# Query and key parts of both attention layers passed through DRAM in the order dimension, head

**Trace summary.** The page is one execution under the profiler, slowest core; times in us unless marked ns, Lnnn a source line. Parts: engine busy times, 40 slices in busy tenths (PEclk is TensorE's granted clock), DMA queues, the critical chain, the costliest instruction groups (busy, mean ns, idle before and its releaser), DMA issues.

```text
span 682.2 us, 11468 instructions
## 1 busy us (share of the span) xinstructions
PE 620.6 (91%) x4452; PEld 478.6 (70%) x4452; DVE 394.6 (58%) x764; ACT 311.8 (46%) x613; POOL 162.3 (24%) x130
## 2 busy tenths in 40 slices
PE   7669889799969889997999998999999999999995
PEld 3548666558547577675698986888788777879862
DVE  1685446742577435653601288656867878778624
ACT  1646442443213333035433376656666655657620
POOL 1008620031000220000100002444444433445411
PEclk9988899899989999999999999899999999999999
DMA  7810012002540404582004301000000000000000
GB/s 271 287 62 2 2 36 89 1 1 62 152 128 19 108 25 133 161 236 52 0 1 112 74 1 61 2 0 1 1 1 1 2 1 31 1 2 1 1 1 31
DMA packets 48084, 36.73 MB, mean 54 GB/s; under 512 B 21408, under 2 KB 38560, under 8 KB 48032
## 3 DMA queue, kind: packets, MB, share of 16 engines
q1 hardware_dynamic: 48032, 36.01, 17.9%
HBM read 31.80 MB, written 4.19 MB: 53 GB/s over the span
## 4 chain that ended last, share of the span: by engine, by line
PE 74%; DVE 12%; ACT 8%; issue 4%; POOL 1%; DMA 0%; POOLq 0%; ACTq 0%; SPq 0%; DVEq 0%
PE psum L1319 15%; PE psum L1602 5%; PE psum L1569 4%; PE psum L1325 4%; PE psum L1327 4%; PE psum L1326 4%; PE psum L1339 3%; PE psum L1397 3%; PE psum L1404 3%; PE psum L1587 3%; PE psum L1428 3%; PE psum L1588 2%; PE psum L1558 2%; PE psum L1589 2%; PE psum L1559 2%
## 5 line engine op out<-in xcount | busy, mean ns | idle before, releaser
L713 POOL TENSOR_TENSOR att<-att,xrden 128x768 f32<-128x768 f32 x64 | 94.0, 1468 | 190.9 <-DVE xrden L1022 190.9
L1139 ACT ACTIVATE att<-psum 128x1536 f32<-128x1536 f32 x32 | 46.4, 1451 | 81.0 <-PE psum L1408 81.0
L1014 DVE TENSOR_REDUCE xnb<-psum 128x1 f32<-128x768 f32 x64 | 61.1, 954 | 24.8 <-PE psum L1560 24.7
L726 POOL TENSOR_TENSOR stats<-stats,powers 128x1 f32<-128x1 f32 x24 | 16.3, 679 | 224.7 <-DVE stats L745 224.7
L1404 PE MATMUL psum<-att 96*128 96x256 bf16 (+1 forms) x256 | 59.3, 249 | 4.6 <-ACT att L1139 3.6
L1280 ACT ACTIVATE att<-psum,xnb 128x768 f32<-128x768 f32 x64 | 57.9, 904 | 11.7 <-DVE xnb L1014 11.6
L1406 PE MATMUL psum<-npartT,tables 96*128 96x256 bf16 (+1 forms) x256 | 57.3, 246 | 0.0
L1569 PE MATMUL psum<-identf,att 128*128 128x128 f32 x384 | 53.3, 275 | 3.7 <-DVE wxqlow_b L1031 3.6
L1397 PE MATMUL psum<-att 96*128 96x128 bf16 (+1 forms) x256 | 43.4, 259 | 8.3 <-DVE nmax L863 8.1
L1408 PE MATMUL psum<-tables 128*128 128x128 bf16 x256 | 50.7, 221 | 0.0
L1290 ACT ACTIVATE end<-psum 128x512 fp32r<-128x512 f32 x64 | 27.9, 488 | 45.3 <-PE psum L1569 45.0
(11 more groups left out here) (216 smaller groups left out, 1516.7 us busy)
## 6 DMA issues: line engine op xcount, KB each, us to landing
att<-feats SPq DMA_DIRECT2D x96, 64.0 KB, 2.4
feats<-att SPq DMA_DIRECT2D x24, 128.0 KB, 2.1
wts<-in_wxq SPq DMA_DIRECT2D x16, 144.0 KB, 2.6
wts<-in_wxo SPq DMA_DIRECT2D x4, 576.0 KB, 8.0
wts<-in_ctx SPq DMA_DIRECT2D x1, 2048.0 KB, 10.0
wts<-in_wo SPq DMA_DIRECT2D x2, 1024.0 KB, 9.8
wts<-in_wf SPq DMA_DIRECT2D x2, 1024.0 KB, 9.9
wts<-in_ctxT SPq DMA_DIRECT2D x1, 2048.0 KB, 9.1
```

Source lines behind the costliest of these rows:

```text
L713: nc.gpsimd.tensor_tensor(v, v, xrden[:, u % 4:u % 4 + 1].to_broadcast([P, KEYS]), ALU.mult).then_inc(xnorm_ready, 1)
L1014: V.tensor_reduce(xnb[:, u % 4:u % 4 + 1], ps[:, 0:KEYS], AX.X, ALU.max, negate=True).then_inc(xnb_ready, 1)
```

**Old kernel.**

| | before |
|---|---|
| median of 3 runs | 686.61 us |
| the profiled execution: time, span | 684.1 us, 682.2 us |
| PE busy | 620.6 us (91%) |
| DVE busy | 394.6 us (58%) |
| ACT busy | 311.8 us (46%) |
| POOL busy | 162.3 us (24%) |
| hardware DMA queue | 48032 packets, 36.01 MB |
| chain that ended last | PE 74%, DVE 12%, ACT 8%, issue 4% |

**Reference program.**

```python
# layer 0: 32 query heads, 8 key heads, 16 dimensions a head, rotary
qkv = einsum('bsd,od->bso', x, w_qkv)
q, k = apply_rope(q), apply_rope(k)
k, v = repeat(k, 4), repeat(v, 4)
scores = where(causal, q @ k.T / 4, min)
out = softmax(scores) @ v
# layer 1: 32 query heads, 32 key heads, 16 dimensions, biases, no rotary
q, k, v = x @ Wq.T + bq, x @ Wk.T + bk, x @ Wv.T + bv
scores = where(causal, q @ k.T / 4, -inf)
out = softmax(scores) @ v
```

**Modification.** Layer 0 drops the parts by token and the transposes by head. Rotary results of all four tiles are kept, in the order chunk, dimension, head (eight heads a chunk). Per batch three "turn" steps transpose the five 128-column chunks of queries and keys in f32; ScalarE and VectorE split the turned tile into three bf16 parts; SyncE stores each part to DRAM and loads the stacks. Because dimension is now outside head, one partition of a stack reads 8 heads x 256 tokens x 2 bytes, 4 KB in one piece. Layer 1 stores in the same order, which its projection gives once GpSimd has permuted the columns of Wq and Wk in eight copies, one beside each layer-0 probs step of the second batch. A layer-1 chunk takes six loads in place of twelve. Each load covers query and key together. Loads of x, wo0, wf0 and others are issued behind the first batch's stacks, wq1 and wk1 behind the second's. All the weaving numbers of these stages are new.

```diff
+HC = P // HD
+UNITS = ((0, DC), (1, 2), (3,))

+    first = weave([("proj", 0, 0), ("proj", 0, 1), ("rope", 0, 0), ("rope", 0, 1)] + turned(0)
+                  + [("rope", 0, 2), ("rope", 0, 3)] + turned(1), [("proj", 0, 2), ("proj", 0, 3)], AFTER["first"])
+    s = weave(first, peaks(0) + ready(0), AFTER["start"])
+    attend = weave(work(0) + work(1) + flush(), peaks(1) + ready(1) + peaks(2) + ready(2), AFTER["ahead0"])

 # SyncE, layer 0
+            def load0_pair(b, part):
+                sp.wait_ge(stored0[part][0], 16 * (b + 1))
+                for s in range(PARTS):
+                    if max(Q_PART[s], K_PART[s]) == part:
...
+                        src = bass.AP(src.tensor, src.offset, [[HC * SEQ, HD], [between * P * SEQ, 2], [1, HC * SEQ]])
...
+                        sp.dma_start(dst, src).then_inc(stacked0[b][0], 16)

 # SyncE, layer 1
-                    filled(sp, ("probs", b, 1 - b, 2 * c + 1))
-                for which, stack in enumerate((qstack, kstack)):
-                    src = feats_out[b, c, part, :, which, :].rearrange("(h d) t -> d h t", d=HD)
-                    for s in slots[part][which]:
-                        sp.dma_start(stack[s * HD:(s + 1) * HD, c * 8:(c + 1) * 8, :], src).then_inc(stacked[c], 16)
+                    filled(sp, ("probs", b, 1 - b, NG - 1 if b == 0 and c >= 2 else 2 * c + 1))
+                for s in range(PARTS):
+                    if max(Q_PART[s], K_PART[s]) == part:
...
+                        src = bass.AP(src.tensor, src.offset, [[HC * SEQ, HD], [between, 2], [1, HC * SEQ]])
+                        dst = stack[s * HD:(s + 1) * HD, :, c * HC:(c + 1) * HC, :].rearrange("p w h t -> p w (h t)")
+                        sp.dma_start(dst, src).then_inc(stacked[c], 16)

 # GpSimd
+                if st[:3] == ("probs", 0, 1):
...
+                    nc.gpsimd.tensor_copy((wq1, wk1)[i][:, kc, :].rearrange("p (c d h) -> p c d h", d=HD, h=HC),
+                                          wraw[:, i, kc, :].rearrange("p (c h d) -> p c d h", d=HD, h=HC)
+                                          ).then_inc(weights_turned, 1)

 # VectorE
-                            V.tensor_tensor(v, v, tok[:, :, 0, :], ALU.subtract).then_inc(rest1_ready, 1)
...
-                            V.tensor_tensor(tok[:, :, third, :], v, tok[:, :, second, :],
-                                            ALU.subtract).then_inc(tok_ready, 1)
+                    release(V.tensor_tensor(rest0[:, n % 2, 0:hi - lo, :],
+                                            ps[:, 0:(hi - lo) * SEQ].rearrange("p (c t) -> p c t", t=SEQ),
+                                            feats0[:, b, 0, lo:hi, :], ALU.subtract), st)
...
+                    V.tensor_tensor(feats0[:, b, 2, lo:hi, :], rest0[:, n % 2, 0:hi - lo, :], feats0[:, b, 1, lo:hi, :],
+                                    ALU.subtract).then_inc(turn_low, 1)

 # TensorE
-                        for h in range(n):
-                            ins = nc.tensor.transpose(ps[0:STK, h * P:(h + 1) * P],
-                                                      tok[:, tl, h0 + h, :, :].rearrange("p s d -> p (s d)"), identb[:, :])
+                    for i, c in enumerate(UNITS[j]):
+                        for tl in range(TB):
+                            at = i * SEQ + tl * P
+                            ins = nc.tensor.transpose(ps[:, at:at + P], heads_of(TB * b + tl)[:, c * P:(c + 1) * P], identf[:, :])
```

More of the change, by code:

```diff
@@ L74 @@
 AFTER = {
[L75 to L80, removed]
[3 rows of a table removed]
+        "first": [10, 11],
+        "start": [12, 13, 14, 16, 16, 19],
+        "ahead0": [0, 1, 3, 5, 6, 6, 8, 9, 10, 12, 12, 16],
+        "ctxq": [2, 6, 6, 13, 14, 14, 15, 16],
+        "ahead": [1, 4, 6, 7, 7, 7, 18, 18, 18, 18, 18, 18, 19, 20, 22, 23, 23, 24, 34, 34, 35, 35, 35, 35, 35,
+        36, 37, 39, 39, 42],
+        "batch": [1, 1, 2, 3, 3, 3, 3, 6, 7, 9, 9, 12, 12, 13, 15, 15, 16, 16, 16, 16, 16, 17, 19, 20, 20, 20,
[3 rows of a table added]
         "queries": [2, 4, 4, 4],
@@ L168, in project, with turned @@
                 ("projv", t0), ("qklow", b, 3), ("projv", t1)]
[L170 to L176, removed]
+    def turned(b):
+        return [("turn", b, 0), ("turnlow", b, 0), ("turn", b, 1), ("turnlow", b, 1), ("turn", b, 2), ("turnlow", b, 2)]
+    first = weave([("proj", 0, 0), ("proj", 0, 1), ("rope", 0, 0), ("rope", 0, 1)] + turned(0)
+                  + [("rope", 0, 2), ("rope", 0, 3)] + turned(1), [("proj", 0, 2), ("proj", 0, 3)], AFTER["first"])
+    s = weave(first, peaks(0) + ready(0), AFTER["start"])
+    attend = weave(work(0) + work(1) + flush(), peaks(1) + ready(1) + peaks(2) + ready(2), AFTER["ahead0"])
     s += weave(attend, [("ctxq", b, c) for b in range(B) for c in range(DC)], AFTER["ctxq"])
@@ L260, in plan_psum @@
             take(st, "B" if st[2] > 0 else "A")
-        elif k == "stack":
-            for part in STACK_PARTS:
-                take(st + part, "O0" if st[2:4] == (0, 0) and part[0] == "k" else "R")
         elif k == "peak":
@@ L269, in plan_psum @@
             take(st, "B")
-        elif k in ("qk", "projv", "peakT", "values", "attnT", "out", "ctxsum", "quantT", "quantmm", "xT",
+        elif k in ("turn", "qk", "projv", "peakT", "values", "attnT", "out", "ctxsum", "quantT", "quantmm", "xT",
                    "ctxK", "ctxV", "latK", "latV", "xq"):
@@ L300, in plan_psum @@
             assert k in ("wsplit", "csplit", "wqsplit", "rope", "shift", "ksplit", "vsplit", "qsplit", "xexp", "xout",
-                         "xbar", "ffnb", "quant", "norm", "split1", "split2", "qklow", "gate", "ctxq"), k
+                         "xbar", "ffnb", "quant", "norm", "turnlow", "qklow", "gate", "ctxq"), k
     return place
@@ L445, in decoder_kernel @@
         ctx_quant = sem("ctx_quant")
[L446 to L449, removed]
+        weights_turned = sem("weights_turned")
+        turn_high, turn_mid, turn_low = sem("turn_high"), sem("turn_mid"), sem("turn_low")
+        stored0 = [[sem(f"stored0_{s}_{j}") for j in range(len(UNITS))] for s in range(3)]
+        stacked0 = [[sem(f"stacked0_{b}_{c}") for c in range(3)] for b in range(B)]
         qk_high, qk_mid, qk_low = sem("qk_high"), sem("qk_mid"), sem("qk_low")
@@ L513, in released @@
             eng.wait_ge(free[place[name][0]], place[name][1])
-        def stack_names(L, b, half):
-            return [("stack", L, b, half, tl) + part for tl in range(TB) for part in STACK_PARTS]
         def wait_xvalue(eng, t, n):
@@ L573, in packed, with store0 @@
                     w(d[:, :, XD:P], src[:, c, QC * XD:XG * XD].rearrange("p (k n) -> p k n", n=TAIL), name)
-            slots = (((0, 1, 2), (0, 3, 5)), ((3, 4), (1, 4)), ((5,), (2,)))
+            def store0(b, j, part):
+                sp.wait_ge((turn_high, turn_mid, turn_low)[part], b * len(UNITS) + j + 1)
+                lo = UNIT_AT[j]
+                n = len(UNITS[j])
+                at = part * DC + UNITS[j][0]
+                between = 3 * DC + part - at if j == 0 else 1
+                dst = feats0_out[b, at, :, :]
+                dst = bass.AP(dst.tensor, dst.offset, [[SEQ, P], [between * P * SEQ, n], [1, SEQ]])
+                sp.dma_start(dst, feats0[:, b, part, lo:lo + n, :]).then_inc(stored0[part][j], 16)
@@ new lines, in load0_pair @@
+            def load0_pair(b, part):
+                sp.wait_ge(stored0[part][0], 16 * (b + 1))
+                for s in range(PARTS):
+                    if max(Q_PART[s], K_PART[s]) == part:
+                        src = feats0_out[b, Q_PART[s] * DC, :, :]
+                        between = 3 * DC + K_PART[s] - Q_PART[s] * DC
+                        src = bass.AP(src.tensor, src.offset, [[HC * SEQ, HD], [between * P * SEQ, 2], [1, HC * SEQ]])
+                        dst = stack[s * HD:(s + 1) * HD, 0, 0:HC, :]
+                        slots = H + kslot(0, b, 0)
+                        dst = bass.AP(dst.tensor, dst.offset, [dst.ap[0], [slots * SEQ, 2], [1, HC * SEQ]])
+                        sp.dma_start(dst, src).then_inc(stacked0[b][0], 16)
@@ new lines, in load0 @@
+            def load0(b, lo, hi, part):
+                for j in range(1, len(UNITS)):
+                    if UNITS[j][0] < hi and lo <= UNITS[j][-1]:
+                        sp.wait_ge(stored0[part][j], 16 * (b + 1))
+                src = feats0_out[b, part * DC + lo:part * DC + hi, :, :].rearrange("c (d h) t -> d c (h t)", d=HD)
+                for s in range(PARTS):
+                    if Q_PART[s] == part:
+                        dst = qstack[s * HD:(s + 1) * HD, lo * HC:hi * HC, :].rearrange("p (c h) t -> p c (h t)", h=HC)
+                        sp.dma_start(dst, src).then_inc(stacked0[b][lo], 16)
@@ new lines, in stacks0 @@
+            def stacks0(b):
+                store0(b, 0, 0)
+                store0(b, 0, 1)
+                if b:
+                    filled(sp, ("probs", 0, 0, 1))
+                load0_pair(b, 0)
+                store0(b, 0, 2)
```

(131 more changed lines are left out.)

94 lines of the change are left out of this document (21 added, 73 removed), and 6 rows, old and new, of the table AFTER.

**After the run.** New time over old: 0.9905, so faster.

| | before | after |
|---|---|---|
| median, same chip runs | 686.90 us (684.94 to 690.26, 11 runs) | 681.61 us (677.77 to 684.11, 11 runs) |
| ratio, with its 95% interval | | 0.9905 [0.9878, 0.9932] |
| the profiled execution: time, span | 684.1 us, 682.2 us | 678.2 us, 676.4 us |
| hardware DMA queue | 48032 packets, 36.01 MB, 17.9% | 45376 packets, 41.91 MB, 25.1% |

The change makes the kernel 5.3 us faster, 0.95%. The forecast was 676.5 us: the right side and inside the range, but with about twice the gain that was measured. The time of an execution goes with its mean granted clock (the changed kernel took 677.8 and 678.2 us at 0.978 and 0.979, and 682.7 to 684.1 us at 0.964 to 0.966), so two profiled executions can differ by that too.

The account below looks back on a forecast made before the run. The prediction took the kernel to be bound by latency up to the first probs. Its terms, 6 + 5 - 1 = 10 us won, gave 676.5 us, with a range from 668 to 686 us.

Parts of the forecast that it names:

- 1 us lost to GpSimd and slots: Layer 1's permutations may hold up norm statistics on GpSimd, and stack loads wait for released slots: 1 us taken off.
- the first gain: Up to the first peakT: removed first-batch transposes, copies and waits outweigh the longer stack path; peakT near 45 us, 6 us won.
- the second: Between 56 and 100 us: the second batch's transposes and evictions are gone, their share of the path put at 5 us.
- the start: Before the first peakT: stacks at about 28 us, projections of tiles 2 and 3 ending near 35 us; 6 us won.
- the way to a slower kernel: Small transfers queue, first stacks come at 40 us, TensorE idles at low clock, weights load late: 692 us; chance of slower 0.10.
- the lost term: The 6 us forecast as won up to the first peakT, expected near 45 us.
- layer 1 gives nothing directly: Layer 1's loads of 2.4 us already hide behind other TensorE work; halving their number is off the path, so no gain.

**Why the forecast had the right side and half the gain missing.**

The forecast was 676.5 us: 6 us won up to the first peakT (the step in which TensorE turns the row maxima of the first four head groups), 5 us between it and 100 us, 1 us lost to GpSimd and slots. Measured were 681.6 us against 686.9 us. In the two profiled spans, 5.8 us apart, the parts are 4.3 us lost up to the first peakT, 9.0 us won up to the first head transposes and 1.1 us won behind them. That the time still fell inside the range is in part luck: the first gain was missed by 10 us, and the second came out larger than forecast.

**What made the kernel faster.** The main cause is the work that left the second batch: 80 bf16 transposes of single heads and their PSUM copies, between the first peakT and the head transposes of batch 0. That stretch shrank from 45.9 to 36.9 us. With the same transposes and copies put back as idle work the kernel took 688.9 us in place of 681.6, and the stretch was 45.4 us again. A part of the 9.0 us is the clock, whose mean over this stretch was 0.92 before and 1.00 after. With the first stacks loaded ahead of time, which leaves the steps of this stretch as they are, it took 38.75 us at 0.92; by these figures an estimate is 7.2 us for the work (45.93 less 38.75, at the same clock) and 1.8 us for the clock (38.75 less 36.94). So this step had the right mechanism, and its term was too small: 5 us forecast, some 7 us measured.

**The step that failed: the start.** The forecast said that the stacks would be there at 28 us, that tile 2's projection would run meanwhile and tile 3's right behind, ending near 35 us, and that the first peakT would come near 45 us. The first peakT came at 55.5 us, 10 us after the forecast and 4.3 us later than before. Up to tile 3's projection the change won little: this projection started at 36.0 us, where before it started at 36.7, and ended at 41.5 us in place of the forecast's 35. The trace gives three reasons. The first turn (the f32 transposes) waits for tile 1's rotary, and TensorE's order puts tile 2's projection behind the turns: it starts at 24.4 us instead of 19.5. From 20 to 35 us the granted clock is 0.67 of full, a mix of the half level (1.2 GHz) and the full one (2.4 GHz), where before it was 1.00; TensorE had stood idle for 3.7 us just ahead. Tile 2's projection took 7.9 us in place of 5.4. And tile 3's projection was not right behind it: it waited for tile 2's rotary, which releases its PSUM slot, and ran from 36.0 us. That rotary, which now writes in the order dimension, head, takes 1.30, 0.57 and 0.57 us in its first three operations, in place of 0.82, 0.40 and 0.40. Behind tile 3's projection the kernel falls 4.3 us behind the one before. The fixed list of steps puts only one peak ahead of this projection, where it had two; the other three pass one by one through a single PSUM slot, and the fourth peak's reductions start at 52.1 us, where before they started at 47.8. The first transposes of the second batch stand ahead of the first peakT too: the row maxima were ready at 54.8 us, and TensorE waited until 55.4 us for VectorE to read one of these turns out of PSUM.

**What did not hold the start.** The forecast named queueing of small transfers, a low clock in the idle time and late weight loads as the way to a slower kernel. The low clock came, behind the wait for the rotary. The forecast had the first stacks at 28 us, by a store of 2.1 us and a load of 2.4 us; the page shows medians of 3.7 and 4.0 us for them (layer 1's among them), and the stacks landed by 33.4 us. But with them loaded ahead of time, from a constant, the kernel took 681.2 us and the first peakT came at 56.2 us: this order of steps hides the pass through DRAM.

**What it is worth.** With tile 2's projection ahead of the turns and tile 3's right behind them, the time was 678.5 us and the peakT still at 54.6 us, since the peaks then handed one PSUM slot to and fro, 4.2 us each. With two slots besides, the reductions followed each other in 2.1 to 2.4 us, the first peakT came at 48.8 us and the kernel took 673.8 us; the profiled span was 5.1 us shorter than the changed kernel's. So the lost term was one of order and of slots, and it was about as large as the whole gain of 5.3 us. A part of it may be the clock, which was 0.50 from 34.5 to 58.5 us with one slot and full again from 42 to 49 us with two. The forecast moved projections in time without asking which step and which slot each had to wait for.

**The clock of the whole.** The changed kernel's median of the mean granted clock is 0.969, that of 25 executions of the kernel before is 0.976. At 0.978 the kernel before took 684.2 to 685.3 us and the changed one 677.8 us, 6.4 to 7.5 us less. So a part of the missing gain goes with a lower clock; that the change itself causes it is not shown.

**Layer 1.** The forecast said that layer 1 gives nothing directly, and took off 1 us for GpSimd's permutations and for stack loads that wait for slots. That was too little. With layer 1 left as it was (no permutations, the old stores and loads, the old places of the weight loads) the kernel took 677.8 us in place of 681.6, and the stretch between the head transposes of layer 0's two batches, in which the permutations stand, was 80.9 us in place of 84.3. VectorE's normalisation took 1.27 us beside a copy of GpSimd and 0.55 us without. That the permutations carry the whole 3.4 us is inferred from such rows. The Trainium skill, page "SBUF — State Buffer", section "Who interferes with whom", says that GpSimd and certain VectorE operations take a pair of SBUF ports in turn, each for its whole instruction; the 1.27 us beside copies of 1.08 us (three in 3.25 us) agree with that, and no run here varied the kind of operation.

**The loads.** The pieces of 4 KB brought no higher rate. Here is one window of the kernel before and then of the kernel after (length; busy us and count of PE, PEld, DVE, ACT, POOL; granted clock, DMA share, GB/s), 260 to 290 us, where layer 1's second stacks are loaded:

```profile
260.00:290.00 30.00, 29.41 (x226) 18.79 (x225) 18.70 (x38) 4.90 (x8) 0.55 (x1) 1.00 0.54 155
```

```profile
260.00:290.00 30.00, 28.54 (x242) 19.24 (x241) 20.76 (x39) 4.63 (x6) 1.10 (x2) 1.00 0.89 196
```

A full share would move 287 GB/s before (155 / 0.54) and 220 GB/s after (196 / 0.89). A chunk is now six loads of 128 KB, which took 4.0 us to landing (median of the page, layer 0's among them), where it was twelve of 64 KB at 2.4 us. No wait of TensorE in layer 1 is put down to a load in either trace, so no cost of this can be seen there.

**What to carry to other kernels.**

When a change shortens each step of a start but puts a new step ahead of a projection, write down for every matmul group the step it stands behind and the PSUM slot it needs, before giving it a time; here that was worth some 5 us or more, and taking away the first stacks' wait for their stores was worth nothing that could be seen. Idle work put back is a cheap way to price work that left a stretch: here 7.3 us of the time for 8.5 us of the stretch. A permutation given to an idle GpSimd still has a price where VectorE's chain runs beside it.

**What the runs showed of the hardware.**

- The granted clock fell to its half level (0.50) at about 19.7 us, after TensorE had stood idle from 17.5 us, and stayed there to 29.9 us. With the gap of 3.7 us filled by matmuls it stayed full from 20 to 35 us.
- The mean granted clock of the changed kernel went from 0.964 to 0.979 between executions, and its time from 684.1 to 677.8 us with it.
- Loads of 128 KB in 4 KB pieces for 16 partitions ran at a lower rate per share of DMA than loads of 64 KB in 512-byte pieces: 220 against 287 GB/s for a full share, mixed with other transfers of the same window.
- A normalisation of 128x512 f32 on VectorE went from 0.55 to 1.27 us while GpSimd copied 128x512 f32.
- Rotary products of VectorE written with a stride of eight elements took 1.30 us for 128x640 f32, against 0.82 us in contiguous order.
